# Logarithm and square of two heads in one ScalarE instruction, decays one head later

## What was changed

Log and square now work on two neighbouring heads in one instruction of 128x2048, after the exp of the odd head. The decay stays one head at a time (its scale is a column per head) and is issued two steps after its head's exp instead of one. VectorE's scan of head h-2 moves from the beginning of its step to a place behind the step's layernorm, residual and router work. The ring gets six slots instead of five; to make room the feed-forward weights have three slots of 4 KB a partition instead of four, and a chunk's slot and semaphore follow from its number over all sequences.

```diff
--- before.py
+++ after.py
@@ -26,7 +26,7 @@
 GROUP = 4
 GROUPS = H // GROUP
 BLK = 32
-RING, WSLOTS = 5, 4
+RING, WSLOTS = 6, 3
 CHUNKS = 16
 HALF = CHUNKS // 2
 NATURAL_LOG_EXP = "natural_log_exp_and_others"
@@ -260,14 +260,15 @@
             def weights(b, c):
 
                 wait(sp, s_ff, CHUNKS * b + c - WSLOTS + 1)
-                dst = ffn_w[:, c % WSLOTS, :]
+                i = CHUNKS * b + c
+                dst = ffn_w[:, i % WSLOTS, :]
                 if c < HALF:
                     sp.dma_start(dst.rearrange("p (k n) -> p k n", k=KC), w1_v[:, :, 256 * c:256 * c + 256])\
-                      .then_inc(s_w[c % WSLOTS], 16)
+                      .then_inc(s_w[i % WSLOTS], 16)
                 else:
                     f = 2 * (c - HALF)
                     sp.dma_start(dst.rearrange("p (f n) -> p f n", f=2), w2_v[:, f:f + 2, :])\
-                      .then_inc(s_w[c % WSLOTS], 16)
+                      .then_inc(s_w[i % WSLOTS], 16)
 
             def one(b, pre=False, ssm=False, before=False, post=False, ffn=False):
                 if ffn:
@@ -417,17 +418,22 @@
             act.preload_act_table_set(NATURAL_LOG_EXP)
             act.wait_ge(s_split, 1)
 
+            def pair(b, h):
+
+                slot = (H * b + h) % RING
+                return u[:, slot:slot + 2, :], (H * b + h) // 2
+
             def square(b, h):
 
-                i = H * b + h
-                wait(act, s_d, i + 1)
+                d, n = pair(b, h)
+                wait(act, s_d, n + 1)
                 if h % GROUP == 0:
                     wait(act, s_y, 2 * (GROUPS * b + h // GROUP - 1))
-                act.activation(x[:, h // GROUP % 2, h % GROUP, :], u[:, i % RING, :], ACT.Square).then_inc(s_xa, 1)
+                act.activation(x[:, h // GROUP % 2, h % GROUP:h % GROUP + 2, :], d, ACT.Square).then_inc(s_xa, 1)
 
             def decay(b, h):
                 i = H * b + h
-                wait(act, s_xa, i + 1)
+                wait(act, s_xa, i // 2 + 1)
                 act.activation(u[:, i % RING, :], u[:, i % RING, :], ACT.Exp, scale=a_t[:, h:h + 1]).then_inc(s_a, 1)
 
             def close(b, pre=False, ssm=False, before=False, post=False, ffn=False):
@@ -437,7 +443,7 @@
                     wait(act, s_z, 2 * H * (b + 1))
                     act.activation(db_parts[:, :], db_raw[:, :], ACT.Copy).then_inc(s_dbh, 1)
                 if ssm:
-                    square(b, H - 1)
+                    decay(b, H - 2)
                     decay(b, H - 1)
 
             def one(b, pre=False, ssm=False, before=False, post=False, ffn=False, careful=False):
@@ -470,19 +476,20 @@
                             act.activation(part, part, ACT.Ln, bias=1.0).then_inc(s_l1, 1)
                         else:
                             act.activation(now, z, ACT.Exp).then_inc(s_zr, 1)
-                        if h:
-                            square(b, h - 1)
+                        if h >= 2:
+                            decay(b, h - 2)
                         if careful:
                             wait(act, s_sp, i + 1)
                             act.sem_inc(s_zr, 1)
-                            act.sem_inc(s_d, 1)
-                        else:
-                            wait(act, s_zr, i + 1)
-                            act.activation(now, now, ACT.Ln, bias=1.0).then_inc(s_d, 1)
-
-                    if ssm:
-                        if h:
-                            decay(b, h - 1)
+                        if h % 2:
+                            both, n = pair(b, h - 1)
+                            if careful:
+                                act.sem_inc(s_d, 1)
+                            else:
+                                wait(act, s_zr, i + 1)
+                                act.activation(both, both, ACT.Ln, bias=1.0).then_inc(s_d, 1)
+                            square(b, h - 1)
+
                     if pre:
                         for t in range(TILES):
                             n = TILES * (b + 1) + t
@@ -710,13 +717,14 @@
                             last.then_inc(s_ft, 1)
                         for c in range(CHUNKS):
                             if h == chunk_step(c):
-                                wait(pe, s_w[c % WSLOTS], 16 * (CHUNKS // WSLOTS * (b - 2) + c // WSLOTS + 1))
+                                i = CHUNKS * (b - 2) + c
+                                wait(pe, s_w[i % WSLOTS], 16 * (i // WSLOTS + 1))
                                 if c < HALF:
                                     if c < 2:
                                         wait(pe, s_fxt, b - 1)
                                     else:
                                         wait(pe, s_hc, HALF // 2 * (b - 2) + c // 2)
-                                    w = ffn_w[:, c % WSLOTS, :].rearrange("p (k n) -> p k n", k=KC)
+                                    w = ffn_w[:, i % WSLOTS, :].rearrange("p (k n) -> p k n", k=KC)
                                     for f in range(2):
                                         col = P * (2 * (c % 2) + f)
                                         for k in range(KC):
...
@@ -930,8 +938,6 @@
                                 wait(dve, s_yth, n + 1)
                                 dve.tensor_tensor(yt_lo[:, :, :].rearrange("p k n -> p (k n)"), ps_b[:, :],
                                                   yt_hi[:, :, :].rearrange("p k n -> p (k n)").bitcast(F32), ALU.subtract).then_inc(s_ytl, 1)
-                    if h >= 2 and ssm:
-                        scan(b, h - 2)
                     if careful:
 
                         wait(dve, s_l1, H * b + h + 1)
@@ -997,6 +1003,8 @@
                     if b == -1 and h == WO_STEP + 4:
                         dve.wait_ge(s_wsplit, 1)
                         dve.tensor_tensor(wo_lo[:, :, :], wo_st, wo_hi[:, :, :].bitcast(F32), ALU.subtract).then_inc(s_wsplit, 1)
+                    if h >= 2 and ssm:
+                        scan(b, h - 2)
                     if pre and h == FLAG_STEP:
 
                         wait(dve, s_pe, TILES * (b + 2))
```

More of the change, by code:

```diff
@@ L726, in one @@
                                     wait(pe, s_gelu, b - 1)
-                                    w = ffn_w[:, c % WSLOTS, :].rearrange("p (f n) -> p f n", f=2)
+                                    w = ffn_w[:, i % WSLOTS, :].rearrange("p (f n) -> p f n", f=2)
                                     for j in range(2):
```

## What the kernel has to compute

```python
delta = jax.nn.softplus(delta_bias[..., :, None] + B_ssm[..., None, :])
def step(hst, d_t):
    hst = jnp.exp(d_t * A) * hst + d_t * d_t
    return (hst, hst)
_, hs = jax.lax.scan(step, h0, d_seq)
y = jnp.einsum('blhn,bln->blh', hs, C_ssm)
y_full = (y[..., None] + xg * Dp).reshape(b, l, dm) * gate     # xg: the layernormed input
h = h + y_full @ Wo
# then, of the layernorm of h: router logits, top 128 of 1024 tokens, a 512-2048-512
# feed-forward (gelu) on those, weighted by softmax, added to the layernorm, plus h
```

## The kernel as it stood

| what | value |
|---|---|
| median of 3 runs | 1770.01 us (1766.45 to 1773.93) |
| profiled execution, its own time | 1770.37 us |
| its span | 1768.6 us |
| VectorE busy | 1400.9 us, 79% |
| ScalarE busy | 1351.4 us, 76% |
| TensorE matmul busy | 1339.9 us, 76% |
| GpSimd busy | 640.3 us, 36% |
| share of the chain that ended last | VectorE 32%, TensorE 29%, ScalarE 22% |
| scans, L880, 256 of them | 623.4 us, 2435 ns each |
| exp, log, square and decay, 256 of each | 260.3, 270.1, 270.3 and 293.3 us |
| weight chunks, L264 to L270, 512 KB each | 128, landing in 5.0 us |

### Profiler output for the unedited kernel

The page is one execution under the profiler, slowest core; times in us unless marked ns, Lnnn a source line. Parts: engine busy times, 40 slices in busy tenths (PEclk is TensorE's granted clock), DMA queues, the critical chain, the costliest instruction groups (busy, mean ns, idle before and its releaser), DMA issues.

```text
span 1768.6 us, 25561 instructions
## 1 busy us (share of the span) xinstructions
PE 1339.9 (76%) x9282; PEld 932.7 (53%) x9282; DVE 1400.9 (79%) x2022; ACT 1351.4 (76%) x1921; POOL 640.3 (36%) x427
## 2 busy tenths in 40 slices
PE   1867758775798778896898778896898648847736
PEld 0645536553576446763676356753576336526424
DVE  6347778998997889888987989788987898794340
ACT  0479999998789878998799888997799869941201
POOL 3433115452343353444343543345433123222210
PEclk9988868997799978997799888997899768868958
DMA  3432113433245443654254433644265304443624
GB/s 121 131 97 72 43 43 114 141 122 134 82 131 175 153 139 100 199 158 136 78 183 159 161 125 96 197 155 138 67 214 159 116 30 150 161 131 125 203 83 137
DMA packets 140673, 228.06 MB, mean 129 GB/s; under 512 B 18240, under 2 KB 51520, under 8 KB 140516
## 3 DMA queue, kind: packets, MB, share of 16 engines
q1 hardware_dynamic: 128436, 205.02, 35.5%
q0 software_dynamic: 12080, 21.15, 4.6%
HBM read 156.74 MB, written 86.11 MB: 137 GB/s over the span
## 4 chain that ended last, share of the span: by engine, by line
DVE 32%; PE 29%; ACT 22%; issue 12%; DMA 3%; POOL 1%; SPq 0%; DVEq 0%; POOLq 0%; ACTq 0%
DVE states L880 12%; PE ps_t L587 5%; ACT u L472 5%; ACT u L431 5%; PE ps_b L587 4%; ACT states L426 4%; PE ps_f L723 3%; PE ps_p L587 3%; PE ps_z L606 3%; DVE one_hot L842 3%; PE ps_y L617 2%; DVE one_hot L839 2%; DVE picked L905 2%; PE ps_f L730 2%; ACT u L481 2%
## 5 line engine op out<-in xcount | busy, mean ns | idle before, releaser
L880 DVE TENSOR_TENSOR_SCAN states<-u,states 128x1024 f32<-128x1024 f32 x256 | 623.4, 2435 | 28.5 <-ACT u L431 28.3
L606 PE MATMUL ps_z<-db_parts,head_sel 64*128 64x512 f32 x512 | 145.2, 563 | 200.5 <-ACT u L472 168.2
L431 ACT ACTIVATE u<-u,a_t 128x1024 f32<-128x1024 f32 x256 | 293.3, 1146 | 0.3
L472 ACT ACTIVATE u<-ps_z 128x1024 f32<-128x1024 f32 x256 | 260.3, 1017 | 40.2 <-PE ps_z L606 40.0
L386 POOL TENSOR_TENSOR q_xd<-q_xd,y 128x512 f32<-128x512 f32 x64 | 101.2, 1581 | 491.5 <-DMA q_xd<-skip 454.9
L481 ACT ACTIVATE u<-u 128x1024 f32<-128x1024 f32 x256 | 270.1, 1055 | 0.3
L426 ACT ACTIVATE states<-u 128x1024 f32<-128x1024 f32 x256 | 270.3, 1056 | 0.0
L606 PEld LDWEIGHTS ps_z<-db_parts,head_sel 64*128 64x128 f32 x512 | 53.5, 206 | 294.9 <-ACT u L472 217.5
L617 PE MATMUL ps_y<-states,b_and_c 128*32 128x128 f32 x4096 | 166.8, 313 | 43.4 <-DVE picked L905 30.5
L376 POOL TENSOR_TENSOR xn<-xn,dp_row 128x512 f32<-128x512 f32 x64 | 97.0, 1515 | 253.1 <-PE ps_x L636 252.7
L617 PEld LDWEIGHTS ps_y<-states,b_and_c 128*32 128x32 f32 x4096 | 124.7, 124 | 90.5 <-issue 65.8
(11 more groups left out here) (167 smaller groups left out, 2873.6 us busy)
## 6 DMA issues: line engine op xcount, KB each, us to landing
ffn_w<-W SPq DMA_DIRECT2D x128, 512.0 KB, 5.0
embedded<-emb SPq DMA_DIRECT2D x64, 256.0 KB, 3.6
skip<-xn SPq DMA_DIRECT2D x64, 256.0 KB, 3.1
gates<-gate SPq DMA_DIRECT2D x64, 256.0 KB
q_xd<-skip SPq DMA_DIRECT2D x64, 256.0 KB, 3.7
q_gate<-gates SPq DMA_DIRECT2D x64, 256.0 KB, 4.5
q_h<-embedded SPq DMA_DIRECT2D x64, 256.0 KB, 2.8
normed<-x SPq DMA_DIRECT2D x64, 256.0 KB, 4.3
```

The lines of the kernel that those rows point to most:

```text
L431: act.activation(u[:, i % RING, :], u[:, i % RING, :], ACT.Exp, scale=a_t[:, h:h + 1]).then_inc(s_a, 1)
L472: act.activation(now, z, ACT.Exp).then_inc(s_zr, 1)
L606: pe.matmul(ps_z[:, half, :], head_sel[low:low + 2 * H, h:h + 1].broadcast_to([2 * H, P]), db_parts[low:low + 2 * H, :], start=False, stop ...
L880: dve.tensor_tensor_scan(s, u[:, i % RING, :], s, 0.0, ALU.mult, ALU.add).then_inc(s_scan, 1)
```

## On the chip

The edit cost 3.5% of the run time.

| | before | after |
|---|---|---|
| median | 1771.16 us (4 runs, 1766.45 to 1773.93) | 1831.82 us (4 runs, 1828.96 to 1836.85) |
| ratio to before, 95% interval | 1 | 1.0352 [1.0323, 1.0382] |
| span of the profiled execution | 1768.6 us | 1829.2 us |
| first exp to end of last scan | 1462.0 us | 1514.8 us |
| end of last scan to end of span | 196.8 us | 203.9 us |

The change costs 61 us. 53 us of it lie where heads are scanned and 7 us in the two passes behind the last scan.

What follows compares the result with a forecast made beforehand. Neither VectorE nor ScalarE was taken as saturated alone; they alternate in waiting for each other. 1770 - 5 - 9 - 28 + 24 + 3 gave about 1755 us, set to 1758 for freed waits turning up elsewhere; range 1730 to 1792.

Steps and rivals of the forecast that it cites:

- the sum of ScalarE's durations: ScalarE's log and square of two heads: about 3.8 us now, 3.74 us as a pair; 5 us less over 128 pairs.
- the wide instruction brings almost nothing: On ScalarE a 128x2048 activation takes 1.91 us, while single 128x1024 ones already start 0.95 us apart, overlapping.
- moving the scan to the end of the step frees other waits: In VectorE's step, layernorm apply, residual add and router counts go out about 2.3 us earlier, feeding the waits of others.
- 28 us less waiting for ScalarE's two copies: VectorE's 185 us of waits for ScalarE's copies shrink by a tenth to a fifth, counted as 28 us.
- 9 us for the router sum: TensorE's 8 router waits each lose 2.3 us, 18 us in all, half of it on the path.
- The term for the start and end of a pass: First scan and last two decays come some 1.5 us later at each end: 3 us a pass, 24 us over eight.
- The term for three weight slots: Three weight slots instead of four may cost about 3 us in passes that only run the feed-forward.
- The rival: Contractions wait for later scans, ScalarE runs dry once in four heads, 0.6 us for 64 groups: 1790 us; slower 0.28.

## Looking back

### Why the prediction was wrong

**The main cause.** Pairing log and square costs about 52 us. A kernel with every other part of the change (six ring slots, three weight slots, scan behind the step's other work, decays a head later), but log and square one head at a time, took 1779.6 us; with the pair it took 1831.8 us. The rest is the late scan, the later decays and the slots together: 1779.6 us against 1768.5 measured beside it, ratio 1.0049, some 9 to 11 us. The prediction failed where it priced the pairing as the sum of ScalarE's durations, 5 us less, and nothing for the step in which both long instructions stand.

**How the pair costs.** Both long instructions stand in the odd steps. In the changed kernel ScalarE has 6.76 us of work in an odd step and 3.57 us in an even one. The odd step grew to 7.06 us, ScalarE idle for only 0.30 us of it. The even step couldn't shrink as much: TensorE and VectorE have their usual work there, and ScalarE idles 1.67 us in it. Over the whole kernel ScalarE waits for TensorE longer than with single logs: 79.9 against 43.3 us for the transposes of `xt_hi`, 117.3 against 103.9 us for those of `yt_hi`, 62.0 against 40.3 us for z. Against single logs the odd step is 1.51 us longer and the even one 0.97 us shorter, 0.54 us a pair. Sixteen pairs in each of eight passes would make 69 us at that rate; the stage with scans is in fact 48.9 us longer (1514.8 against 1465.9 us), as the first and the last pass with scans lost under 1 us each and the six between them 5.7 to 10.3 us each. On the chain that ended last ScalarE has 25% of the span, against 18% with single logs. This tells where the time goes in the changed kernel. It doesn't make uneven steps the whole reason: with the square moved to the even steps ScalarE's work was nearly even (5.36 and 4.87 us), and the kernel still took 1834.2 us.

**The forecast that the wide instruction brings almost nothing held.** It had log and square of two heads take 5 us less as pairs over the whole kernel. A 128x2048 log takes 1.908 us and two 128x1024 ones 2 x 0.95 us from start to start. The Trainium skill (ScalarE: Activation LUTs, What ACT_TABLE_LOAD costs) gives 186 ns + 0.833 ns an element for immediate operands and an overlap of about 93 ns of back-to-back activations. An estimate by that has the wide one take 1.89 us and the narrow ones start 0.95 us apart; the trace agrees. With the pair's log and square issued as two narrow instructions each, in the same order, the kernel took 1842.3 us. The width then saves some 10 us by the medians, with overlapping intervals, and it didn't decide the sign.

**The forecast that moving the scan to the end of the step frees other waits held in part, and its sum failed.** It counted 28 us less waiting for ScalarE's two copies and 9 us for the router sum. In the changed kernel the waits for the copies fell from 185.2 to 151.0 us and TensorE's for the router sum from 53.7 to 38.2 us. Yet the late scan alone, in the kernel before, took 19 us off the copy waits (to 165.8) and 14 off the router's (to 40.0) and made the kernel 1782.3 us, 13 us slower than the 1769.3 measured beside it. Waits of engines that take turns were counted as if time taken out of them came off the end: that step failed, by its sign. With the pair the late scan is a repair: with pairs and the scan in its old place the kernel took 1895.0 us, scans waiting 215.4 us for decays.

**The term for the start and end of a pass, 3 us a pass and 24 us in all, was too large, and the pair is little of it.** From the end of a pass's last scan to the start of the next pass's first there were 6.6 us before and 10.3 us after (means of seven). But 9.2 us are there with single logs too, and 9.3 us with the late scan alone, which the prediction didn't count here, and 9.5 us with pairs and the scan at its old place: either alone brings near 3 us, both together 3.7. The passes grew less at these places: from a pass's last exp to the next's first it is 11.2 us before and 12.8 after, 11 us over the seven.

**The term for three weight slots, 3 us, was too small.** The ring of six and the three weight slots alone cost 5.8 us (1775.1 against 1769.3). In that kernel's profile the stretch behind the last scan is 5.5 us longer (202.3 against 196.8), and the stage with scans isn't (1458.5 against 1462.0).

**The rival named the wrong chain.** It gave 1790 us, the right side, by contractions that wait for the later scan, and they do (12.9 us before, 60.2 after). With single logs they wait 64.2 us in a kernel of 1779.6 us, so this is not where the loss comes from. The step that failed is that ScalarE was costed by the sum of its durations, 5 us less, and never step by step; the trace before already showed the steps (6.14 and 5.69 us) and how little idle time ScalarE had in them (0.75 and 0.67 us), so that a step with 1.8 us more work had to grow.

The Trainium skill (Perfetto Trace Analysis, Optimizing Scalar/DVE Operations) says that grouping into larger operations can improve throughput "if the engine is saturated". In the pass where ScalarE is nearest to that (the first one with scans; busy 149.11 of 151 us from 110 to 261 us in the trace before) the change cost only 1.8 us (153.7 against 151.9 us from exp to exp), but it gained nothing there either. In the second pass, ScalarE is busy 156.33 and VectorE 153.26 of 163 us from 262 to 425 us, and the change cost 10.4 us (174.3 against 163.9), more than in any other; in the next five it cost 5.5 to 9.8 us each.

**What stays open.** How the 52 us divide between work held back behind the pair and heads finished late. Three kernels each took one of these away: the square moved into even steps gave 1834.2 us, the copies put ahead of the pair 1839.0 us, decays one step earlier 1848.6 us. Each shrank its wait, and others grew: with the square moved, scans waited 142.8 us for decays (83.3 in the changed kernel); with the copies first, ScalarE waited 146.1 us for the transpose of `yt_hi` (117.3); with decays earlier, VectorE waited 141.7 us for `xt_hi` (103.8). Decays end about as late after their exp with single logs (13.8 us for even heads) as in the changed kernel (14.3 us), which speaks against lateness as the larger part. It is shown that every placement of the pair that was tried costs, not that none could do without. A ring of more slots or a second buffer for z was not tried.

A part of the 52 us may go through TensorE's clock, which the prediction left out too; how large a part is open. TensorE spent 586 us at 1.2 GHz in the changed kernel and 544 us with single logs, and took 1364.0 us against 1345.1 for the same matmuls, 19 us more; a 128x512 one took 0.63 us at that level and 0.40 us at 2.4 GHz. No run held the clock, so it is not shown whether the lower clock lengthened the steps or the longer idle times brought it.

### What to carry to other kernels

In a loop where in-order engines hand work round within a step, cost a change by step and parity, not by an engine's total: with the others' work fixed, what one step gains is lost if another grows by more. A fused instruction is worth its saved overhead (here, by 10 us over 128 pairs, some 0.1 us for each pair) only where its inputs come together anyway; here joining two heads cost 52 us as wide instructions and 63 us as narrow ones. A wait that grew is not the cause until a run shows it grown without the loss: here two such waits were as large in a kernel 52 us faster.

### What the runs showed that had not been expected

- Edits that look separable are not. Moving the scan to the end of its step costs 13 us in the kernel before and saves 63 us (1895.0 against 1831.8) in the paired one.
- Scans of one shape do not take one time. Most took 2.28 us; in the kernel before 46 of 256 took over 2.6 us, 38.7 us more in all, and in the changed one 48 with 48.0 us more. All 46 ran beside a GpSimd instruction, 34 of them beside its residual add; the 143 scans before that had none beside them took 2.26 to 2.32 us. One in the changed kernel took 5.41 us, with two GpSimd `tensor_tensor` beside it (start us, us, instruction):

```profile
725.96 1.30 POOL L377 TENSOR_TENSOR xn<-xn,dp_row 128x512 f32<-128x512 f32 x1
727.22 1.28 POOL L395 TENSOR_TENSOR q_h<-q_h,x 128x512 f32<-128x512 f32 x1
...
725.25 5.41 DVE L888 TENSOR_TENSOR_SCAN states<-u,states 128x1024 f32<-128x1024 f32 x1
```

The Trainium skill (GPSIMD Engine Reference, Key points) says that GpSimd shares its SBUF interfaces with VectorE, in contention with instructions of two SBUF inputs, as the scan is. The traces fit that; no run here took the GpSimd work away, so the cause is not shown.
